# A state-space phase on one core: D times the input summed by TensorE, the result copied by ScalarE, part of softplus moved from VectorE to GpSimd, the first layer norm taken into the phase ahead, four banks for the up product

## The edit

- ffn0: the up product gets four PSUM banks in place of two, and TensorE waits for the product of four slots before in place of two.
- The state-space phase's layer norm of the first batch (statistics, power, normalization, transposes, copy) is run during the last supertile pair of the ffn0 before it, at the slots of SSM_AHEAD.
- The first half's pieces: SiLU of the convolution comes before the gate's copy, the exponential of A_log moves behind the SiLU, and VectorE does what GpSimd and ScalarE did (the remainders of B and C, the sum of softplus, delta, du).
- In every half: D times the input is a matmul with D on the diagonal of the weights, first in the sum's bank; ScalarE copies the sum ("y"). The subtraction for the logarithm's rest (L1600, one VectorE instruction) becomes a ScalarE instruction (minus one) and two GpSimd subtractions ("um").

```diff
+        SSM_AHEAD = {"vector": {12: "stats0", 16: "stats1"}, "gpsimd": {13: "pow0", 17: "pow1"},
+                     "scalar": {15: "xn0", 21: "norm0", 22: "xn1", 25: "norm1"}, "tensor": {20: "norm0", 24: "norm1"}}
...
+                    if last and m.ahead and q in SSM_AHEAD[lane]:
+                        m.ahead(m, SSM_AHEAD[lane][q])
...
+            def up_bank(self, par, q):
+                return banks[2 + (q % 4 if self.kind == 0 else (par * self.slots + q) % 3)]
+            def ups(self, q):
+                return 3 if self.kind == 1 else 4 if q >= 4 else 5
...
                 three(GB[b][:, :], 0, q, D["xh"][par][:, :], D["xl"][par][:, :], True, True).then_inc(m_gate, 1)
-                e.wait_ge(m_h, mm + (CREDIT - 1))
-                three(UB[b][:, :], 1, q, D["xh"][par][:, :], D["xl"][par][:, :], True, True).then_inc(m_up, 1)
+                if not isinstance(mm, int) or mm + CREDIT + 1 > m.ups(q):
+                    e.wait_ge(m_h, mm + (CREDIT + 1 - m.ups(q)))
+                three(m.up_bank(par, q)[:, :], 1, q, D["xh"][par][:, :], D["xl"][par][:, :], True, True).then_inc(m_up, 1)
...
-            "scalar": [("c0", 2), ("c1", 3), ("g", 5), ("silu", 6), ("ts", 7), ("xn0", 7), ("bc", 8), ("dt", 9),
-                       ("exp", 10), ("ln", 11), ("mid", 11), ("xn1", 12), ("norm", 14)],
-            "vector": [("stats0", 2), ("stats1", 6), ("w", 11), ("result", 13)],
-            "gpsimd": [("y0", 1), ("y1", 2), ("pow0", 3), ("bias", 5), ("pow1", 7), ("rest", 9),
+            "scalar": [("y", 0), ("c0", 2), ("c1", 3), ("g", 5), ("silu", 6), ("ts", 7), ("xn0", 7), ("bc", 8), ("dt", 9),
+                       ("exp", 10), ("um", 10), ("ln", 11), ("mid", 11), ("xn1", 12), ("norm", 14)],
+            "vector": [("stats0", 2), ("stats1", 6), ("result", 13)],
+            "gpsimd": [("y0", 1), ("y1", 2), ("pow0", 3), ("bias", 5), ("pow1", 7), ("rest", 9), ("um", 11),
                        ("low", 12), ("sum", 12), ("delta", 13), ("du", 14)]}
         SSM_FIRST = {
-            "tensor": ("norm", "c0", "c1", "g", "ts", "bc", "dt"),
-            "scalar": ("xn0", "xn1", "norm", "c0", "c1", "g", "silu", "ts", "bc", "dt", "exp", "ln", "mid"),
-            "vector": ("stats0", "stats1", "w"),
-            "gpsimd": ("pow0", "pow1", "rest", "low", "sum", "delta", "du")}
+            "tensor": ("c0", "c1", "g", "ts", "bc", "dt"),
+            "scalar": ("c0", "c1", "silu0", "g", "silu1", "neg", "ts", "bc", "dt", "exp", "ln"),
+            "vector": ("low", "w", "du"),
+            "gpsimd": ()}
...
-            def finish(c):
-                e.wait_ge(s_acc, (c + 1) * UNITS)
-                e.wait_ge(s_y3, 2 * c)
-                for blk in range(2):
-                    V.scalar_tensor_tensor(D["y2"][:, blk, :], D["cv"][:, c % 2, blk, :], ssm_D[:, blk:blk + 1],
-                                           YBANK[blk][:, :], ALU.mult, ALU.add).then_inc(s_y, 1)
...
+                elif what == "um":
+                    e.wait_ge(s_w, c + 1)
+                    for blk in range(2):
+                        G.tensor_tensor(D["ez"][:, blk, :], D["y2"][:, blk, :], D["ez"][:, blk, :], ALU.subtract).then_inc(s_sum, 1)
...
+                elif what == "um":
+                    e.wait_ge(s_exp, c + 1)
+                    S.activation(D["y2"][:, :, :], D["uz"][:, :, :], ACT.Identity, bias=minus_one[:, :]).then_inc(s_w, 1)
+                elif what == "y":
+                    e.wait_ge(s_acc, (c + 1) * UNITS)
+                    e.wait_ge(s_y3, 2 * c)
+                    for blk in range(2):
+                        S.activation(D["y2"][:, blk, :], YBANK[blk][:, :], ACT.Copy).then_inc(s_y, 1)
...
             def back(c, n):
                 if n == 0:
                     e.wait_ge(s_y, c * 2)
+                    e.wait_ge(s_Dd, 2)
+                    for blk in range(2):
+                        T.matmul(YBANK[blk][:, :], D["Dd"][:, blk, :], D["cv"][:, c % 2, blk, :], start=True, stop=False)
                 for blk in range(2):
                     u = c * UNITS + 2 * n + blk
                     e.wait_ge(s_mult, u + 1)
-                    T.matmul(YBANK[blk][:, :], ident[:, :], D["sc"][:, u % RING, :], start=(n == 0),
+                    T.matmul(YBANK[blk][:, :], ident[:, :], D["sc"][:, u % RING, :], start=False,
                              stop=(n == SSM_N - 1)).then_inc(s_acc, 1)
```

More of the change, by code:

```diff
@@ L53, in build @@
         ident = sb("ident", [P, P])
+        minus_one = sb("minus_one", [P, 1])
         identb = sb("identb", [P, P], BF16)
@@ L511, in build @@
         m_zeros = sem("m_zeros")
-        GB, UB, YB, MISC = banks[0:2], banks[2:5], banks[6], banks[7]
+        GB, YB, MISC = banks[0:2], banks[6], banks[7]
         CREDIT = 2
@@ L521, in build, with __init__ @@
         class Mlp:
-            def __init__(self, kind, calls):
+            def __init__(self, kind, calls, ahead=None):
                 self.kind = kind
+                self.ahead = ahead
                 self.slots = SLOTS0 if kind == 0 else SLOTS1
@@ L736, in gated @@
                 slot, routed = par * m.slots + q, q < m.routed
-                bank = UB[slot % m.ups]
+                bank = m.up_bank(par, q)
                 e.wait_ge(m_silu, mm + (CREDIT + 1))
@@ L758, in weighted @@
                     e.wait_ge(m_hl, mm + (CREDIT + 1 - m.ring))
-                    nc.vector.tensor_tensor(D["h"][:, slot % m.ring, :], UB[slot % m.ups][:, :], D["wb"][:, q % WB_RING, :],
+                    nc.vector.tensor_tensor(D["h"][:, slot % m.ring, :], m.up_bank(par, q)[:, :], D["wb"][:, q % WB_RING, :],
                                             ALU.mult).then_inc(m_h, 1)
@@ L977, in finish @@
                     e.wait_ge(m_xadd, j + m.sup0)
+                    if m.ahead and isinstance(j, int) and j == NSUP - 1:
+                        e.wait_ge(s_evac, 2)
                     for k in range(SUP):
@@ L1587, in ssm_sync, with ssm_vector @@
                                 ).then_inc(s_bs[G % 2], 16)
-        def ssm_vector(e, ln0, opening):
+        def ssm_vector(e, ln0, opening, ahead=None):
             D = ssm
@@ L1595, in prep @@
                     i = c * 2 + int(what[-1])
+                    if ahead:
+                        e.wait_ge(m_nb, ahead[0].sup0 + NSUP)
                     e.wait_ge(s_nb, i)
                     ln_vector_stats(e, i + ln0, i, negate=True)
+                elif what == "low":
+                    e.wait_ge(s_evac, product(0, "bc") + 1)
+                    V.tensor_tensor(D["r"][:, :], D["v0"][:, :], D["bc"][0:96, 0, :], ALU.subtract).then_inc(s_rest, 1)
+                    e.wait_ge(s_rest, 1)
+                    for j in (1, 2):
+                        last = V.tensor_copy(D["bc"][32 * j:32 * (j + 1), 0, :], D["r"][32 * j:32 * (j + 1), :])
+                    last.then_inc(s_mid, 1)
+                    e.wait_ge(s_mid, 1)
+                    V.tensor_tensor(D["bc"][64:96, 0, :], D["r"][64:96, :], D["bc"][64:96, 0, :], ALU.subtract).then_inc(s_low, 1)
+                elif what == "du":
+                    e.wait_ge(s_ln, 1)
+                    for blk in range(2):
+                        V.tensor_tensor(D["lz"][:, blk, :], D["zr"][:, blk, :], D["lz"][:, blk, :], ALU.add).then_inc(s_sum, 2)
+                    e.wait_ge(s_w, 1)
+                    for blk in range(2):
+                        e.wait_ge(s_sum, 2 * blk + 2)
+                        V.tensor_tensor(D["delta"][:, 0, blk, :], D["lz"][:, blk, :], D["ez"][:, blk, :],
+                                        ALU.subtract).then_inc(s_delta, 1)
+                    for blk in range(2):
+                        e.wait_ge(s_delta, blk + 1)
+                        V.tensor_tensor(D["du"][:, 0, blk, :], D["delta"][:, 0, blk, :], D["cv"][:, 0, blk, :],
+                                        ALU.mult).then_inc(s_du, 1)
                 elif what == "w":
@@ L1638, in back @@
                     V.tensor_tensor(D["sc"][:, u % RING, :], D["st"][:, u % RING, :], CBANK[:, :], ALU.mult).then_inc(s_mult, 1)
+            if ahead:
+                prep(ahead[1], 0)
+                return
             V.memset(D["xT"][:, 0:SSM_K - 1], 0.0).then_inc(s_const, 1)
@@ L1645, in ssm_vector, with ssm_pool @@
             ssm_order("vector", prep, 0, nothing, back, opened)
-            finish(HALVES_S - 1)
             opening(5, 6)
             prep("result", NB - 1)
-        def ssm_pool(e, ln0, opening):
+        def ssm_pool(e, ln0, opening, ahead=None):
             D = ssm
@@ L1688, in prep @@
                     e.wait_ge(s_mid, c + 1)
[L1689 to L1692, removed]
+                    e.wait_ge(s_dbu, (c - 1) * UNITS + 2 * (12 + 2))
                     G.tensor_tensor(D["bc"][64:96, c % 2, :], D["r"][64:96, :], D["bc"][64:96, c % 2, :], ALU.subtract).then_inc(s_low, 1)
                     e.wait_ge(s_low, c + 1)
+                elif what == "um":
+                    e.wait_ge(s_w, c + 1)
```

(48 more changed lines are left out.)

42 lines of the change are left out of this document (19 added, 23 removed).

## The computation

```python
# ffn0: every expert's gate and up product, weighted by the router
gate = silu(einsum('th,ehi->eti', x, Wg) + bg)
up = einsum('th,ehi->eti', x, Wu) + bu
down = einsum('eti,eih->eth', gate * up, Wd) + bd
...
# state-space block; I, N, R, K = 256, 16, 64, 4
xn = x * rsqrt(mean(x * x) + 1e-6) * norm_scale
hidden, gate = split(xn @ in_w + in_b, 2)
conv = silu(sum(conv_w[k] * pad(hidden)[:, k:k + T] for k in range(4)) + conv_b)
ts, Bm, Cm = split(conv @ xproj_w)                # 64, 16, 16 columns
delta = softplus(ts @ dt_w + dt_b)
A = -exp(A_log)
def step(state, (h_t, d_t, g_t, B_t, C_t)):
    new = exp(A * d_t) * state + d_t * B_t * h_t
    y = einsum('bin,bn->bi', new, C_t) + D * h_t
    return new, y * g_t
out = scan(step) @ out_w + out_b
```

## The kernel as it stood

| what | value |
|---|---|
| median of 3 runs | 2238.34 us (2229.47 to 2243.45) |
| the profiled execution: its time, its span | 2228.72 us, 2227.0 us |
| mean granted clock of TensorE | 0.921 |
| second ffn0, 560 to 880 us: TensorE busy, VectorE busy | 297.76 us, 218.77 us |
| start of the state-space phase, 880 to 955 us: TensorE, VectorE, granted clock | 35.84 us, 14.50 us, 0.73 |
| state-space phase, 960 to 1440 us (480 us): VectorE busy | 440.79 us |
| the same stretch: GpSimd, TensorE, ScalarE busy | 390.66, 382.90, 302.76 us |

### One profiled run, no edit

How to read it: one execution, slowest core, us unless ns; L and a number is a source line. 1 busy time by engine, 2 the same in 40 slices (tenths; PEclk the granted TensorE clock), 3 DMA queues, 4 the chain that set the end, 5 groups by cost and what they waited for, 6 DMA issues and landing times. The chain is left out here.

```text
span 2227.0 us, 29218 instructions
## 1 busy us (share of the span) xinstructions
PE 1856.0 (83%) x8076; PEld 1235.6 (55%) x8076; DVE 1610.3 (72%) x3588; ACT 1260.9 (57%) x2285; POOL 1202.3 (54%) x1048
## 2 busy tenths in 40 slices
PE   7789999978899999477777887768888699978888
PEld 5667767745676777123333332336665265656666
DVE  6666676662666666179989999987888555656887
ACT  5356666632666666556566656536665433325665
POOL 1345555540455556278887878754555033433555
PEclk9789999967999999789999999899998799977999
DMA  6023333300333333012111212102221000002223
GB/s 160 1 92 106 101 98 107 112 10 0 102 108 99 101 105 101 20 50 74 57 67 58 67 57 75 59 28 85 88 84 49 1 1 1 1 1 67 82 82 114
DMA packets 82950, 148.82 MB, mean 67 GB/s; under 512 B 14983, under 2 KB 22404, under 8 KB 82820
## 3 DMA queue, kind: packets, MB, share of 16 engines
q1 hardware_dynamic: 82820, 147.32, 20.8%
HBM read 143.60 MB, written 3.67 MB: 66 GB/s over the span
## 5 line engine op out<-in xcount | busy, mean ns | idle before, releaser
L879 POOL TENSOR_TENSOR mlp_hl<-mlp_h,mlp_hh 128x512 fp32r<-128x512 f32 x416 | 536.4, 1291 | 444.7 <-ACT mlp_hh L825 436.2
L825 ACT ACTIVATE mlp_hh<-mlp_h 128x512 fp32r<-128x512 f32 x416 | 262.2, 630 | 242.7 <-PE bank L897 132.4
L895 PE MATMUL bank<-mlp_xh,f_hi 128*128 128x512 f32 x800 | 339.6, 424 | 61.4 <-DVE mlp_h L759 52.6
L1723 POOL TENSOR_TENSOR ssm_dbu<-ssm_du,ssm_bs 128x512 f32<-128x512 f32 x256 | 318.0, 1274 | 31.5 <-DVE ssm_st L1626 31.5
L747 DVE SCALAR_TENSOR_TENSOR bank<-bank,bu_sb,mlp_sil 128x512 f32<-128x512 f32 x256 | 193.8, 757 | 181.5 <-ACT mlp_sil L837 178.2
L897 PE MATMUL bank<-mlp_xh,f_lo 128*128 128x512 f32 x800 | 318.8, 399 | 0.0
L896 PE MATMUL bank<-mlp_xl,f_hi 128*128 128x512 f32 x800 | 318.2, 398 | 0.0
L759 DVE TENSOR_TENSOR mlp_h<-bank,mlp_wb 128x512 f32<-128x512 f32 x384 | 265.6, 692 | 22.3 <-DVE bank L747 6.9
L1904 PE MATMUL bank<-ssm_sc,ident 128*128 128x512 f32 x512 | 271.0, 655 | 1.0 <-DVE ssm_sc L1638 1.0
L1810 ACT ACTIVATE bank<-ssm_delta,ssm_negA 128x512 f32<-128x512 f32 x256 | 171.3, 688 | 144.1 <-DVE ssm_st L1626 138.7
L895 PEld LDWEIGHTS bank<-mlp_xh,f_hi 128*128 128x128 f32 x800 | 153.1, 191 | 131.4 <-DVE mlp_h L759 81.2
(11 more groups left out here) (418 smaller groups left out, 3426.6 us busy)
## 6 DMA issues: line engine op xcount, KB each, us to landing
mlp_wb<-mlp_rows SPq DMA_DIRECT2D x512, 128.0 KB, 2.9
ssm_bs<-ssm_rows SPq DMA_DIRECT2D x64, 512.0 KB, 3.6
mlp_wb<-mlp_rows SPq DMA_DIRECT2D x128, 256.0 KB, 3.1
X<-in_L_attn_a_x SPq DMA_DIRECT2D x4, 512.0 KB, 5.7
out<-X SPq DMA_DIRECT2D x8, 256.0 KB, 3.6
st<-in_L_ffn_w SPq DMA_DIRECT2D x3, 512.0 KB, 5.1
mlp_rows<-mlp_wT SPq DMA_DIRECT2D x16, 64.0 KB
ssm_cw<-in_L_attn_a_conv_w SPq DMA_DIRECT2D x1, 512.0 KB, 3.4
```

The lines of the kernel that those rows point to most:

```text
L825: nc.scalar.activation(D["hh"][:, b, :], D["h"][:, b, :], ACT.Copy).then_inc(m_hh, 1)
L879: nc.gpsimd.tensor_tensor(D["hl"][:, b, :], D["h"][:, b, :], D["hh"][:, b, :].bitcast(FP32), ALU.subtract).then_inc(m_hl, 1)
L895: nc.tensor.matmul(dst, weights(k, q, 0), hi, start=start, stop=False)
L1723: G.tensor_tensor(D["dbu"][:, u % DBU_RING, :], D["du"][:, c % 2, blk, :], D["bs"][:, g % 2, n % GROUP, :], ALU.mult).then_inc(s_dbu, 1)
```

## Forecast, written ahead of the run

The prediction took a chain of single pieces to bound the state-space phase's start and VectorE its halves, with TensorE waiting in ffn0. Start 24 + halves 17 + ffn0 8 = 49 us less: 2189 us, range 2168 to 2214 us.

## On the chip

The kernel now needs 1.2% less time.

The changed kernel takes 2208.8 us (median of 4 runs, 2208.23 to 2209.7) against 2233.9 us (4 runs, 2226.99 to 2243.45): ratio 0.9881, 95% interval 0.9855 to 0.9906, so about 25 us faster. Its profiled execution has a span of 2207.4 us, at a mean granted clock of 0.927.

The account below looks back on a forecast made before the run.

Parts of the forecast that it names:

- The start: Start of the state-space phase, a chain of single pieces taking 56.1 us to its first scan: 24 us less in sum.
- The layer norm's 14.6 us: Start of the state-space phase: the first batch's layer norm leaves the phase, 14.6 us less.
- VectorE in GpSimd's place behind the logarithm: Start of the state-space phase, logarithm's end to scan: 11.3 us on GpSimd becomes an estimated 5.5 us, 6 us less.
- The new order: Start of the state-space phase: SiLU ahead of the gate and one exponential table load less give 3 to 4 us.
- ffn0, forecast at 8 us: ffn0: more banks lift TensorE's 17.4 us wait, the down product then waits for GpSimd; 4 us for each of two phases.
- The halves, forecast at -17 us: State-space halves: VectorE loses 3.2 us each, times eight 25 us; GpSimd gives back a third, 17 us remain.
- VectorE sets the pace: State-space halves: VectorE, 440.79 us busy of 480, sets the pace; TensorE's and ScalarE's additions fit into idle time.
- The rival, GpSimd as the pace of every half: State-space halves: each gains 6 us, nothing from ffn0, 2262 us; chance of over 1% slower 0.04.

## Looking back

### Why the prediction was right in its direction and twice too large

Forecast was a time of 2189 us, 49 us less; it became 2208.8 us, 25 us less, within the range given. The main cause of the gain is the start of the state-space phase: from the barrier to the first scan it takes 29.3 us where it took 56.3 us, -27.0 us. With the first layer norm put back into the phase this stretch took 44.0 us and the kernel 2217.15 us. The second cause is ffn0's four banks for the up product: with two banks the two ffn0 took 12.9 us more together, and the kernel 2227.39 us. Against these stand 7.1 us that the layer norm costs in the ffn0 that now does it, and 5.5 us by which the state-space halves grew. (The state-space phase goes through eight halves, two to a batch.) That the time still fell within the range is partly luck: the start and the banks gave 8 us more than forecast, which made up for the layer norm's cost that the forecast had left out, while the term of the halves was off by 22 us.

- **The start, forecast at 24 us, measured at 27.0.** The layer norm's 14.6 us were right (14.7 us by the run that put it back). VectorE in GpSimd's place behind the logarithm gives 6.3 us (11.3 to 5.0 us) for a forecast 6. The new order gave about 6 us for 3 to 4 forecast: with the layer norm in the phase, from its last copy's end to the logarithm's end it took 24.1 us, and 30.2 us in the kernel before, with two table loads of ScalarE in that row in place of three. These last two are read from the traces; no run has the one without the other. In kernels with the same start it took 27.6 to 30.2 us, so the 27.0 us are good to about 2 us.
- **The layer norm's new place was given no price.** It was not for nothing: with it the second ffn0 takes 281.2 us, without it 274.1 us. Half of what the move gives at the start is paid back there.
- **ffn0, forecast at 8 us, measured at 12.9.** The mechanism was right, the size too small: the forecast let the down product take back half of the 17.4 us that TensorE waited for VectorE's product. In the first ffn0 the gate and up products wait 9.1 us less (15.6 to 6.5) and the down product only 2.0 us more (2.8 to 4.8): 7.1 us. In the second the down product waits 8.8 us, but 5.2 us when the layer norm is not done there.
- **The halves, forecast at -17 us, measured at +5.5. This is the step that failed:** "VectorE sets the pace", read from 440.79 us busy of 480, with TensorE's and ScalarE's additions fitting into their idle time, so that 3.2 us less of VectorE's work was counted as 3.2 us less of each half. VectorE is busiest, but at given steps it waits for an engine that works through its own list in order. (The halves are counted from 0: an even one is the first of its batch, an odd one the second.) In the odd halves, ScalarE's softplus pieces run 9.05 us without a gap up to the exponential that the scan needs, and the subtraction taken from VectorE lay under them; the instruction put on ScalarE in its place makes it 10.22 us, and the scan waits 2.48 us where it waited 0.17. With the subtraction back on VectorE, the halves took 534.8 us in place of 542.9. In the even halves TensorE's 7.65 us of output products hold VectorE at about the same steps, so the 2.37 us taken out became waiting (2.79 to 4.87 us). The move of D times the input did save 1.2 us in each odd half (66.6 us with it undone, 65.4 in the changed kernel); in an even one, where TensorE works without a gap, it cost 0.6 us where TensorE's granted clock was 0.54 and gave 0.5 us where it was 1.00. So an odd half came out level: 1.2 us saved, 1.4 us lost. The growth itself lies at the ends: +2.8 us in the first half (1.5 from the D products at a granted clock of 0.50, about 1.1 from the softplus pieces' move) and +1.0 us in the last, gone with the subtraction back on VectorE.
- **The rival, GpSimd as the pace of every half (2262 us), did not come,** but it was near: with 2.94 us more on GpSimd and 1.15 us less on ScalarE, the scan waited 2.48 us for GpSimd one step on, and the halves grew to 553.9 us.

Open: how the cost of the subtraction's move (8.1 us in the halves) divides in the even halves. In an odd half 1.2 us are ScalarE's instruction and 0.2 us GpSimd's two, by the waits with the subtraction back on VectorE; in the even halves TensorE's clock changes a half by up to 1.2 us between executions with the same code there, which is as much as the pieces looked for, and nothing was run in which GpSimd's two are taken away alone.

### What to carry to other kernels

A busy share of 92% does not make an engine the pace: before work is moved off it, look at the steps where that work stands, and ask what the engine waits for right behind it. Work that lies under another engine's unbroken row is free, as VectorE's subtraction was here, and moved onto that engine it is paid in full (1.15 us of work, 1.17 us longer). Chains that run alone at a phase's start are the better place to look: here the 14.7 us of the layer norm came off the start in full, less the 7.1 us that its new place charges.

### What the runs showed of the hardware

- The same VectorE instruction on 1024 elements with two SBUF inputs took 1.22 us while GpSimd stood idle, and 2.37 us at 1138.50 us in the kernel before, where GpSimd's products ran until 1139.79 us. The Trainium skill, page "SBUF — State Buffer", section "SBUF: two separate sides", says that VectorE (with two SBUF inputs) and GpSimd take a shared pair of ports as a lock for a whole instruction, the other waiting; the trace agrees. Part of the 1.71 us that the forecast counted as VectorE's work was such waiting.
- TensorE's D products cost no time in an odd half. Before, TensorE stood idle 2.69 us ahead of the half's first sums, and in the next stretch the granted clock was 0.5 (1.2 GHz): four records of sums took 3.35 us. After, it stood idle 1.50 us, the clock stayed at 1.0 (2.4 GHz), and four records of D and four of sums took 1.88 us each. The idle time alone does not tell which level follows, and the half does not depend on it: with D times the input back on VectorE, TensorE stood idle 2.70 us at the start of halves 3 and 5 alike, the granted clock of the next 3.2 us was 0.50 in the one and 1.00 in the other, and both took 66.6 us. The windows of the stretches before and after the change:

```profile
1164.10:1167.30 3.20, 3.20 (x5) 1.29 (x5) 3.17 (x4) 1.38 (x2) 3.20 (x4) 0.50 0.10 37
```

```profile
1136.10:1139.80 3.70, 3.70 (x10) 1.57 (x11) 3.67 (x5) 1.52 (x3) 3.70 (x4) 1.00 0.21 76
```
